# GNN message-passing kernel: five PSUM banks instead of three for two products, edge weights put into the chunk one-hots on VectorE, one more pair of 18 on ScalarE

**Profile.** One profiled execution on the slowest core, in us unless ns is written; L12 is line 12 of the kernel. 1 busy time (PEld: TensorE's weight loads), 2 busy tenths in 40 slices (PEclk: granted clock), 3 DMA queues, 4 the chain that ended last, 5 costly groups with the idle time before them and its releaser, 6 DMA issues.

```text
span 9912.4 us, 149245 instructions
## 1 busy us (share of the span) xinstructions
PE 5786.3 (58%) x47433; PEld 4087.2 (41%) x47433; DVE 4200.1 (42%) x14256; ACT 3074.2 (31%) x7752; POOL 4028.6 (41%) x4177
## 2 busy tenths in 40 slices
PE   2256656666565665656565566655665666565655
PEld 1134434344343443434343344433334555555543
DVE  6444444444444444444444444444443333333333
ACT  0122222322222222222222222222223444444443
POOL 5543333333334333443333434334333444444442
PEclk6677777777777777777777777777777777777776
DMA  3211101111011111111111111101101333333331
GB/s 79 51 32 29 28 22 32 32 29 29 22 31 33 29 28 25 28 33 29 29 28 25 33 29 29 28 25 33 29 18 48 77 80 79 79 82 77 81 83 35
DMA packets 700924, 407.53 MB, mean 41 GB/s; under 512 B 550800, under 2 KB 569943, under 8 KB 699943
## 3 DMA queue, kind: packets, MB, share of 16 engines
q1 hardware_dynamic: 567065, 260.64, 11.7%
q0 software_dynamic: 133184, 138.25, 5.2%
HBM read 287.94 MB, written 110.61 MB: 40 GB/s over the span
## 4 chain that ended last, share of the span: by engine, by line
PE 38%; issue 24%; another core or an unknown queue 21%; DVE 12%; DVEq 3%; ACT 1%; DMA 0%; SPq 0%; POOL 0%; ACTq 0%; POOLq 0%
PE PS L1412 15%; PE PS L1458 9%; PE PS L1426 8%; DVE Xr L887 3%; DVE wlo L1117 3%; DVE PS L881 2%; DVEq L787 2%; PE PS L1450 1%; PE PS L1343 1%; PE PS L1341 1%; ACT VT L665 1%; PE PS L1404 0%; DVEq L1189 0%; DVE O L871 0%
## 5 line engine op out<-in xcount | busy, mean ns | idle before, releaser
L579 POOL DMA_INDIRECT sorted_d<-S,sidx x3125 | 3045.5, 975 | 4440.8 <-DVE sidx L900 3467.4
L1412 PE MATMUL PS<-khot,wlo 128*128 128x343 bf16 x12528 | 2371.6, 344 | 2222.8 <-issue 1308.1
L665 ACT COPY VT<-PS 128x343 f32<-128x343 f32 x4176 | 1873.4, 475 | 2549.1 <-remote 1589.9
L1412 PEld LDWEIGHTS PS<-khot,wlo 128*128 128x128 bf16 x12528 | 1229.6, 105 | 3272.5 <-issue 1609.8
L1116 DVE TENSOR_SCALAR khot<-iota_k,acol 128x686 bf16<-128x686 f16 x2088 | 847.9, 406 | 3873.7 <-PE PS L1412 1976.7
L1426 PE MATMUL PS<-VT,Hs 128*64 128x126 f32 x22736 | 1589.7, 289 | 624.1 <-issue 568.4
L1426 PEld LDWEIGHTS PS<-VT,Hs 128*64 128x64 f32 x22736 | 1386.3, 146 | 835.9 <-issue 748.1
L1458 PE MATMUL PS<-Hs,S 128*65 128x128 f32 x7808 | 1138.4, 301 | 758.8 <-issue 698.4
L588 POOL DMA_INDIRECT S<-h_tab,gsrc_i x1037 | 978.5, 944 | 1294.2 <-DMA gew<-in_edge_weight 995.8
L1458 PEld LDWEIGHTS PS<-Hs,S 128*65 128x65 f32 x7808 | 996.8, 154 | 896.8 <-issue 825.3
L1117 DVE SCALAR_TENSOR_TENSOR wlo<-iota_b,acol,PS 128x384 bf16<-128x384 bf16 x2088 | 1263.6, 605 | 0.0
(11 more groups left out here) (282 smaller groups left out, 2274.6 us busy)
## 6 DMA issues: line engine op xcount, KB each, us to landing
S<-sorted_d SPq DMA_DIRECT2D x495, 260.0 KB, 2.7
S<-in_edge_attr SPq DMA_DIRECT2D x125, 800.0 KB
sorted_d<-S,sidx POOLq DMA_INDIRECT x3125
S<-h_tab,gsrc_i POOLq DMA_INDIRECT x1037
h_tab<-Hs SPq DMA_DIRECT2D x7, 448.0 KB
Hs<-rec_d SPq DMA_DIRECT2D x2, 1568.0 KB
out<-VT SPq DMA_DIRECT2D x6, 448.0 KB, 6.0
src_c<-in_src SPq DMA_DIRECT2D x125, 12.5 KB
```

The lines of the kernel that those rows point to most:

```text
L579: pool.indirect_dma_start(out=sorted_d, out_offset=bass.IndirectOffsetOnAxis(ap=sidx[:, q, t:t + 1], axis=0), in_=es[:, q, t, :], in_offse ...
L665: nc.scalar.copy(A_out[:, h * (B // 2):(h + 1) * (B // 2), k * SPAN:(k + 1) * SPAN], A_ps[(2 * k + h) % 3].rearrange("p (h d) -> p h d", d ...
L1412: last = mm(A_ps[(2 * k + h) % 3], wlo[:, k % 3, n, :], khot[:, k % 3, h * KH:(h + 1) * KH], start=(n == 0), stop=(n == 2))
```

**Timings so far.**

| | us |
|---|---|
| median of 3 runs (lowest, highest) | 9908.57 (9907.61, 9913.73) |
| profiled execution: its own time / its span | 9914.27 / 9912.4 |
| batch stage, 4500 to 7300: PE, DVE, ACT, POOL busy | 1691, 1239, 787, 1109 of 2800 |
| pair stage, 7300 to 9400: PE, DVE, ACT, POOL busy | 1255, 776, 917, 886 of 2100 |
| granted TensorE clock in the two stages | 0.75 and 0.76 of full speed |

**Computes.**

```
h = relu(layernorm(x))
hW = h @ W + b
x = x + segment_sum(edge_weight[:, None] * hW[src], dst)        # first block
h = relu(layernorm(x))
v_e = segment_sum(edge_attr, src) / max(count(src), 1)          # mean of edge rows by source
out = batchnorm(relu(concat[h, v_e, global[0]] @ W1 + b1))      # then two more such layers
x = x + out
```

**Change tried.**

- The 36 half products of a batch go round five PSUM banks (0, 1, 2, 5, 7) where they went round three. Bank 5 is also where the rows product of the batch before lies until ScalarE has copied it (`s_MT`), and bank 7 is one of the two of the ranks (`s_nx`; the ranks wait in turn for the last copy out of bank 7).
- The products of the pairs go round five banks (2, 3, 5, 6, 7) where they went round three.
- ScalarE no longer multiplies the gathered rows by the edge weights (`weigh`, 17 activations a chunk). VectorE makes the chunk's one-hots in 17 `tensor_scalar` of 128x128, compare and multiply by the weight, in place of one `tensor_tensor` of 128x2176; they are spread over three places between pairs. `window` waits for the gather itself.
- The additions of a chunk come four pairs later in VectorE's order (j = 5 instead of 1).
- ScalarE makes the one-hots of 8 pairs in 18 instead of 7.

```diff
...
 PR = 6
-ON_ACT = (1, 4, 6, 9, 11, 14, 16)
+ON_ACT = (1, 3, 5, 7, 10, 12, 14, 16)
 LEAD = 3
...
 MADE = [BY_ACT[0:n + 1].count(BY_ACT[n]) for n in range(2 * PPC + LEAD)]
+
+A_BANK = [(0, 1, 2, 5, 7)[n % 5] for n in range(30)] + [0, 1, 2, 5, 0, 1]
+A_PREV = [max([m for m in range(n) if A_BANK[m] == A_BANK[n]], default=None) for n in range(2 * TA)]
+LAST_7 = max(n for n in range(2 * TA) if A_BANK[n] == 7)
+P_BANK = [(2, 3, 5, 6, 7)[j % 5] for j in range(2 * PPC)]
+P_BACK = [min(d for d in range(1, 2 * PPC + 1) if P_BANK[(j - d) % (2 * PPC)] == P_BANK[j]) for j in range(2 * PPC)]
 
...
 
-        A_ps = [bank(n, KH) for n in range(3)]
+        A_ps = [bank(n, KH) for n in A_BANK]
         rank_ps = [bank(4, KB), bank(7, KB)]
...
         win_ps = [bank(n, P) for n in (0, 1)]
-        pair_ps = [bank(n, P, W) for n in (2, 3, 5)]
+        pair_ps = [bank(n, P, W) for n in P_BANK]
         f_ps = bank(7, P, D)
...
         s_ip = sem("iota_in_psum")
-        s_mw = sem("chunk_weighted")
         s_xc = sem("centred")
...
                     nc.scalar.copy(A_out[:, h * (B // 2):(h + 1) * (B // 2), k * SPAN:(k + 1) * SPAN],
-                                   A_ps[(2 * k + h) % 3].rearrange("p (h d) -> p h d", d=SPAN)).then_inc(s_ke, 1)
+                                   A_ps[2 * k + h].rearrange("p (h d) -> p h d", d=SPAN)).then_inc(s_ke, 1)
 
...
             batch_columns(NB - 1)
-
-            def weigh(c, q, rounds):
-                act.wait_ge(s_gm[q], 48 * rounds)
-                act.wait_ge(s_g[q], 16 * TG * rounds)
-                for t in range(TG):
-                    rows = gat[:, q, t * D:(t + 1) * D]
-                    last = nc.scalar.activation(rows, rows, ACT.Copy, scale=gew[:, q, t:t + 1])
-                last.then_inc(s_mw, 1)
 
...
                     pair(j, j, 1)
-            weigh(0, 0, 1)
             with act.Fori(0, NL) as i:
...
                         pair(2 * PPC * i + j + LEAD, j + LEAD, 2 * PPC // LR * i + (j + LEAD) // LR + 1)
-                    if j == PPC - 1:
-                        weigh(2 * i + 1, 1, i + 1)
-                weigh(2 * i + 2, 0, i + 2)
-            for c in range(2 * NL + 1, CA):
-                weigh(c, c % 2, c // 2 + 1)
 
...
 
-            def ranks(m, q, n, freed=None, by_step=False):
+            def ranks(m, q, n, freed=None, by_step=False, evicted=None):
 
                 dve.wait_ge(s_L, m + 1)
+                if evicted is not None:
+                    dve.wait_ge(s_ke, evicted)
                 at = pos_f[:, n, :]
...
                         keys(i + 2, TB)
-                    ranks(UB * i + 2 * UB + j, j, j % 2, freed=16 * T * i + 32 * T)
+                    ranks(UB * i + 2 * UB + j, j, j % 2, freed=16 * T * i + 32 * T,
+                          evicted=2 * TA * (BI * i + j) + LAST_7 + 4)
                     if j == 0:
...
 
-            def chunk(c, q, rounds):
+            def chunk_places(c, q, rounds):
 
...
                 dve.wait_ge(s_wp, c + 2)
-                V.tensor_tensor(S_oh.rearrange("p (t i) -> p t i", i=P),
-                                iota_ps.unsqueeze(1).broadcast_to([P, TG, P]),
-                                drel[:, 0:TG].unsqueeze(2).broadcast_to([P, TG, P]), ALU.is_equal).then_inc(s_S, 1)
+
+            def chunk_weights(q, t0, t1):
+                for t in range(t0, t1):
+                    last = V.tensor_scalar(S_oh[:, t * P:(t + 1) * P], iota_f[:, :], drel[:, t:t + 1], gew[:, q, t:t + 1],
+                                           ALU.is_equal, ALU.mult)
+                return last
+
+            def chunk(c, q, rounds):
+                chunk_places(c, q, rounds)
+                chunk_weights(q, 0, TG).then_inc(s_S, 1)
 
...
                 a = VT[0:W, ds(to, P)]
-                V.tensor_tensor(a, a, pair_ps[j % 3], ALU.add)
+                V.tensor_tensor(a, a, pair_ps[j % (2 * PPC)], ALU.add)
                 V.drain().then_inc(s_pa, 1)
...
                     if j == 1:
+                        chunk_places(2 * i + 1, 1, i + 1)
+                    if j == PPC + 1:
+                        chunk_places(2 * i + 2, 0, i + 2)
+                    if j % PPC in (2, 3):
+                        chunk_weights(1 - j // PPC, 6 * (j % PPC - 2), 6 * (j % PPC - 1))
+                    if j % PPC == 4:
+                        chunk_weights(1 - j // PPC, 12, TG).then_inc(s_S, 1)
+                    if j == 5:
                         add_chunk(2 * i)
-                        chunk(2 * i + 1, 1, i + 1)
-                    if j == PPC + 1:
+                    if j == PPC + 5:
                         add_chunk_odd(2 * i + 1)
-                        chunk(2 * i + 2, 0, i + 2)
             add_pair(NP - LR, 0)
...
                     for h in range(2):
-                        pe.wait_ge(s_ke, 2 * (TA * b + k) + h + 1)
+                        a = 2 * k + h
+                        if A_PREV[a] is not None:
+                            pe.wait_ge(s_ke, 2 * TA * b + A_PREV[a] + 4)
+                        elif A_BANK[a] == 5 and before is not None:
+                            pe.wait_ge(s_MT, b)
+                        elif A_BANK[a] == 7:
+                            pe.wait_ge(s_nx, b + 2 * UB)
                         for n in range(3):
-                            last = mm(A_ps[(2 * k + h) % 3], wlo[:, k % 3, n, :], khot[:, k % 3, h * KH:(h + 1) * KH],
+                            last = mm(A_ps[a], wlo[:, k % 3, n, :], khot[:, k % 3, h * KH:(h + 1) * KH],
                                       start=(n == 0), stop=(n == 2))
...
 
-            def window(c, q):
+            def window(c, q, rounds):
                 pe.wait_ge(s_S, c + 1)
-                pe.wait_ge(s_mw, c + 1)
+                pe.wait_ge(s_g[q], 16 * TG * rounds)
                 pe.wait_ge(s_wa, c + 1)
...
                 pe.wait_ge(s_oha if BY_ACT[j] else s_oh, made)
-                pe.wait_ge(s_pa, p + 3)
+                pe.wait_ge(s_pa, p + 6 - P_BACK[j % (2 * PPC)])
                 for t in range(UT):
-                    last = mm(pair_ps[j % 3], ld[:, j % LR, t, :], poh[:, j % PR, t * P:(t + 1) * P],
+                    last = mm(pair_ps[j % (2 * PPC)], ld[:, j % LR, t, :], poh[:, j % PR, t * P:(t + 1) * P],
                               start=(t == 0), stop=(t == UT - 1))
...
 
-            window(0, 0)
+            window(0, 0, 1)
             pair(0, 0, 1)
...
                     if j == PPC - 1:
-                        window(2 * i + 1, 1)
-                window(2 * i + 2, 0)
+                        window(2 * i + 1, 1, i + 1)
+                window(2 * i + 2, 0, i + 2)
             pair(2 * PPC * NL + 1, 1, BY_ACT[0:2 * PPC].count(BY_ACT[1]) * NL + MADE[1])
...
             for c in range(2 * NL + 1, CA):
-                window(c, c % 2)
+                window(c, c % 2, c // 2 + 1)
                 if c == 2 * NL + 2:
...
```

**Outcome.** The kernel now needs 0.75% less time.

| | us |
|---|---|
| before, on the same chip (10 runs) | 9919.54 (9907.61 to 9938.95) |
| after (9 runs) | 9845.86 (9830.88 to 9858.6) |
| ratio, 95% interval | 0.9925 (0.9915 to 0.9935) |
| profiled execution after: its own time / its span | 9865.7 / 9863.9 |

The account below looks back on a forecast made before the run. No engine was taken to fill the batch stage; a stall returning with every batch bounds it. Gains of 140 us (batch stage), 80 (pair stage) and 20 (tail) sum to 240, less a little for overlap: 9690 us, range 9540 to 9860.

Parts of the forecast that it names:

- Batch stage, forecast 1.2 us a batch or 140 us: Batch stage: five banks let TensorE stand two half products further ahead, at most 1.8 us a batch; taken 1.2, over 115 batches.
- The stall itself: Batch stage: TensorE's completions reach the others late while GpSimd issues its 25 scatters; banks do not change that.
- Pair stage, forecast 1.5 us a chunk and 80 us: Pair stage: ScalarE nets 2.4 us off 37.5 us a chunk; with the deeper ring 1.5 us gained over 54 chunks.
- 20 us for the tail: Tail of the kernel: a gain of 20 us, counted beside the pair stage's 80 us.
- room for VectorE: Pair stage: VectorE's additions wait 640.8 us of 1200 for products, so it can take on costlier one-hots.
- The strongest way to a slower time: Pair stage: VectorE's small operations delay additions and one-hots, 2 us on 61 chunks; batch stage gains nothing; about 10,030 us; slower 0.09.

**Why the forecast was right in direction and three times too large.**

The forecast was 9690 us, 230 us less than before; measured were 9845.86 us, 74 us less, ratio 0.9925 (0.9915 to 0.9935). The time lay inside the stated range, near its upper end; the range was 320 us wide, so that says little.

**The main cause.** Both stages are a burst of indirect transfers from GpSimd, in which TensorE moves at a fraction of its rate (before, 2.8 matmul records a us in a burst of scatters, 7.7 outside), plus the work that TensorE and VectorE have outside of it. The change leaves the bursts and TensorE's work as they were. It took away waits between the engines, and more than half of what it took away came back as longer matmuls at a lower granted clock (0.73 of 1.2 us a batch, 1.1 of 1.6 us a chunk). With six scatters more a batch became 7.9 us longer (69.9 against 62.0 us); with 8 gathers of 17 left out a chunk of the changed kernel fell from 37.57 to 27.90 us. Starting the burst of gathers 3 us earlier gained nothing: TensorE had to catch up 4 us longer behind it. The five banks of the batch stage alone gave 0.66% of the 0.75% (ratio 0.9934, interval 0.9914 to 0.9955); all of the pair stage's changes together gave 0.1% (0.999, 0.9975 to 1.0005).

**Batch stage, forecast 1.2 us a batch or 140 us: the wait was sized right, the step from wait to time failed.** Measured were 0.43 us a batch between the first and the last rows copy, 50 us. The forecast read that with five banks instead of three TensorE could stand two half products further ahead when the stall ends, each worth 0.9 us, and took 0.6 us off for the one-hots and for bank 5. The traces show just that: TensorE issued 93.8 matmul records in a burst instead of 87.3, and its idle time before these products fell by 1.2 us a batch (18.75 and 18.65 us in two traces with three banks; 17.48, 17.60 and 17.48 in three with five). The term that failed was one that the sum put at nothing: that the products themselves would cost what they cost before. They took 0.73 us a batch more (20.38 and 20.34 us with three banks; 21.12, 21.08 and 21.08 with five), a mean of 352 ns instead of 343, at a granted clock of 0.84 instead of 0.87 while they ran. Mean time and clock multiplied give 294 and 297 ns, so the clock accounts for nearly all of it.
- The wait changed its name more than its size. In 3000 us the waits on ScalarE's copies fell by 172 us, waits on VectorE's one-hots (a ring of three tiles, six halves) rose by 98 us and 71 us of waits on the rows copy out of bank 5 came anew; what fell in sum were 63 us that the profile couldn't name. The division is rough: two traces with the same batch stage differ by 52 us in the waits on ScalarE's copies. A deeper ring of one-hots wasn't tried.
- A batch isn't one case but five. The loop has five batches, and from the end of a burst to the next ranks the time fell by 1.6 us in one of them, by 0.35, 0.33 and 0.26 us in three, and by 0.06 us in the one where the burst falls on the rows product (means over bursts 10 to 119; a run that left the batch stage alone differed from the kernel before by up to 0.23 us in the same stretches). The clock goes with it: from 7.2 to 11.5 us behind the burst it was 0.93 before and 0.91 after in the batch that gained 1.6 us, and lower by 0.06 to 0.12 in the four others. In the batch that gained nothing TensorE crawls through matmuls that no ring of banks concerns. Three lines of its timeline after show it slow down 3.5 us behind the first scatter (4431.41), issue two matmuls behind a gap in the burst, and recover 3.7 us behind the end of the last (4463.02); from 4434.9 to 4466.7 it issued 62:

```profile
...
4434.91 0.53 PE L1439 MATMUL PS<-VT,Hs 128*64 128x126 f32 x5 [0.16 <-issue]
...
4456.91 0.58 PE L1439 MATMUL PS<-VT,Hs 128*64 128x126 f32 x2 [2.11 <-issue]
...
4466.75 5.08 PE L1439 MATMUL PS<-VT,Hs 128*64 128x126 f32 x45 [0.24 <-issue]
...
```

- The size was taken from one batch of the timeline before. Five in a row, there for the reading, would have shown that bursts fall on different work.

**The stall itself was left as it is: right, but it is more than late completions.** A burst of scatters lasted 31.7 us in both kernels, and ScalarE got through 5.5 and 5.6 copies in it. The forecast put the stall down to TensorE's completions reaching the others late. But the part of the rows product shown above has no wait for another engine among its matmuls, and TensorE slowed down there as well; so signals that reach others late can't be all of it.

**Pair stage, forecast 1.5 us a chunk and 80 us, and 20 us for the tail: wrong step.** The forecast took 4.2 us of weighing a chunk from ScalarE, gave back 1.8, and counted 1.5 of the 2.4 as time. The relief came (ScalarE's busy time fell by 2.3 us a chunk), the time did not: a chunk went from 37.69 to 37.57 us, the tail gave 6 us. Nothing had shown that TensorE waited for ScalarE. The row that decides was there before the change: in 1200 us TensorE waited 37.5 us for VectorE and 14.9 us ahead of the windows, 1.6 us a chunk in all. These waits did go. But the same matmuls then took 1.1 us a chunk longer, at a granted clock of 0.73 instead of 0.77, and 0.5 us more passed in waits that nothing names. VectorE's additions waited 640.8 us, which was read as room for VectorE. That was right; but 142.0 us of it were waits for TensorE's products by name and 415.7 us had no name, and a wait of VectorE for TensorE is no sign that relief of the others brings time.

**The strongest way to a slower time** was that VectorE's 17 small operations would cost 5.1 us a chunk instead of 2.4 and delay the catching up. They cost 4.7 us, but VectorE had the room: with the pair stage's changes alone the kernel was not slower (0.9975 to 1.0005).

**What stays open.** Why TensorE slows down in a burst isn't shown. The runs show that it does, for about as long as the transfers last, from 3.5 to 6 us after the first to 3 or 4 us after the last. Loading of code isn't the reason in the pair stage: from 8190 to 8270 us of the kernel after, with two bursts, no packet of an instruction queue moved. Why the granted clock is lower where waits have gone isn't shown either; it was 0.84 under the products in three traces with five banks and 0.87 in two with three (0.86 against 0.88 on the other chip), and in the pair stage 0.73 in three traces with the changes and 0.77 in two without. Whether the relief of ScalarE begins to count when the burst is short is left half open: with 9 gathers the changed kernel's chunk was 0.74 us shorter than that of the kernel before (27.90 against 28.64 us), in one run each and on different chips.

**What to carry to other kernels.**

When one engine's burst slows another down, relief elsewhere buys only the waits outside the burst: cut a period at its events and look at which of its parts a change touches, before adding up busy time that goes away. Waits of the engine that the others wait for give a first estimate of what relief of the others can bring; here it was 1.6 us a chunk, and one row said so. It is no strict bound, as unnamed waits can fall too (63 us in the batch stage). A wait that goes is not yet time gained: look at the busy time and the clock of the same matmuls on both sides, and over the same batches. A deeper ring shifts the limit to the next ring in the loop (PSUM banks, then one-hots, then the bank that another product holds), so price it over all positions of an unrolled loop and not at one.

**What the runs showed of the hardware.**

- TensorE slows down while GpSimd issues indirect transfers, though DMA engines were busy for a quarter of the time only. In 14.6 us at the end of a burst of gathers of the kernel after it issued 12 matmul records, with no releaser named for its waits; in the 7.3 us from the start of the window ahead of that burst it issued 82:

```profile
...
8228.70:8236.00 7.30, 7.30 (x82) 7.10 (x82) 3.29 (x10) 7.09 (x20) 1.04 (x2) 1.00 0.35 80
8244.00:8258.60 14.60, 3.78 (x12) 2.21 (x12) 3.21 (x8) 3.79 (x10) 9.00 (x10) 0.50 0.20 42
...
```

  The Trainium skill, page "SBUF — State Buffer", section "SBUF: two separate sides", says: "A DMA cannot be slowed by a compute op, and vice versa." The traces measure a compute engine that is slowed while GpSimd's transfers run, 12 records in 14.6 us against 82 in 7.3; whether SBUF has a part in that, no run here tells, and the measurement decides what to plan with.
- TensorE's granted clock falls in these stalls: late in a burst it is at half (0.50), and behind it the catching up of the kernel after runs at a mean of 0.63, so partly at 1.2 GHz. The Trainium skill, page "TensorE: Matmul & The Clock Gate", section "HAM oscillation — how this bites in real kernels", describes a clock that falls in each wait of a loop and is low when work starts again; by that rule, the trace agrees, with 0.50 late in the burst, 0.63 at its catching up and 1.00 in the stretch that follows.
- Chips differ. The kernel before took 10156.95 us on one and 9924.29 on another. The pair stage didn't differ (37.57 and 37.64 us a chunk of the changed kernel). The batch stage before, unchanged in the kernel with 9 gathers of 17, lasted 7228.4 us on the first of these, and that of the changed kernel, in the run that only loaded the source lists of the pair stage early, 7134.8 us: by these single traces the five banks were worth 0.81 us a batch there and not 0.43. Traces on one chip spread too: with five banks and nothing else changed ahead of the pair stage the batch stage took 7056.0 and 7017.1 us, with three 7089.3 us.
